# Moments product of a two-layer interaction network on four row strips of 32 rows

## The diff under test

The moments product takes four strips of 32 rows, two samples each, in place of two of 64. The block diagonal is 2 x 40 = 80 wide, each strip writes a PSUM bank of its own for all four sub-blocks, and ScalarE copies the four banks with one instruction a chunk. The diagonal is filled with two instructions a tile in place of four.

```diff
-HALVES = 2
-HALF = P // HALVES
-HALF_SAMPLES = HALF // DIM
+STRIPS = 4
+STRIP = P // STRIPS
+STRIP_SAMPLES = STRIP // DIM
...
-        diag = sb("diag", [P, TILE_SUBS, HALF_SAMPLES, MOMENTS])
+        diag = sb("diag", [P, TILE_SUBS, STRIP_SAMPLES, MOMENTS])
...
-        mom_ps = ctx.enter_context(nc.psum_tensor("mom_ps", [P, MOM_ROUNDS, HALVES, 512], F32))
+        mom_ps = ctx.enter_context(nc.psum_tensor("mom_ps", [P, STRIPS, 512], F32))
...
-        MOM = HALF_SAMPLES * MOMENTS
+        MOM = STRIP_SAMPLES * MOMENTS
...
-            def store_moments(c, k, r):
-                act.wait_ge(mom_sum, HALVES * (MOM_ROUNDS * c + r + 1))
-                first = (k % TILE_CHUNKS * SUBS + r * MOM_SUBS) * SUB_SAMPLES
-                dst = moments[:, k // TILE_CHUNKS, :, first:first + MOM_SUBS * SUB_SAMPLES]
-                nc.scalar.copy(dst.rearrange("p m (j h b) -> p m j h b", j=MOM_SUBS, h=HALVES),
-                               mom_ps[:, r, :, :MOM_SUBS * MOM].rearrange("p h (j b m) -> p m j h b", j=MOM_SUBS, m=MOMENTS)
+            def store_moments(c, k):
+                act.wait_ge(mom_sum, STRIPS * (c + 1))
+                dst = moments[:, k // TILE_CHUNKS, :, k % TILE_CHUNKS * CHUNK:(k % TILE_CHUNKS + 1) * CHUNK]
+                nc.scalar.copy(dst.rearrange("p m (j h b) -> p m j h b", j=SUBS, h=STRIPS),
+                               mom_ps[:, :, :SUBS * MOM].rearrange("p h (j b m) -> p m j h b", j=SUBS, m=MOMENTS)
                                ).then_inc(mom_done, 1)
...
                         if g == MOMENTS_AT and before:
-                            for r in range(MOM_ROUNDS):
-                                store_moments(c - 1, k1, r)
+                            store_moments(c - 1, k1)
...
-                        if k % TILE_CHUNKS == 0 and DIAGONAL_AT <= g and not (is_last(s) and k == CHUNKS):
+                        if k % TILE_CHUNKS == 0 and g - DIAGONAL_AT in range(STRIP_SAMPLES) and not (is_last(s) and k == CHUNKS):
                             fill_diagonal(2 * s + k // TILE_CHUNKS, g - DIAGONAL_AT)
...
-                pe.wait_ge(diag_done, HALF_SAMPLES * (tile + 1))
-                at_least(pe, mom_done, MOM_ROUNDS * c)
-                for r in range(MOM_ROUNDS):
-                    for i in range(MOM_SUBS):
-                        j = r * MOM_SUBS + i
-                        for h in range(HALVES):
-                            half = slice(h * HALF, (h + 1) * HALF)
-                            last = mm(mom_ps[:, r, h, i * MOM:(i + 1) * MOM], x1_sb[half, k % 2, j * OUT:(j + 1) * OUT],
-                                      diag[half, k % TILE_CHUNKS * SUBS + j, :, :], start=True, stop=True)
-                            if i == MOM_SUBS - 1:
-                                last.then_inc(mom_sum, 1)
+                pe.wait_ge(diag_done, STRIP_SAMPLES * (tile + 1))
+                at_least(pe, mom_done, c)
+                for j in range(SUBS):
+                    for h in range(STRIPS):
+                        strip = slice(h * STRIP, (h + 1) * STRIP)
+                        last = mm(mom_ps[:, h, j * MOM:(j + 1) * MOM], x1_sb[strip, k % 2, j * OUT:(j + 1) * OUT],
+                                  diag[strip, k % TILE_CHUNKS * SUBS + j, :, :], start=True, stop=True)
+                        if j == SUBS - 1:
+                            last.then_inc(mom_sum, 1)
```

More of the change, by code:

```diff
@@ L65 @@
 PAIR_BUFS = 4
-MOM_SUBS = 2
-MOM_ROUNDS = SUBS // MOM_SUBS
 MOMENTS_AT = 2
@@ L137, in tower @@
         ident_sb = sb("ident_sb", [P, P])
-        mask_sb = sb("mask_sb", [P, HALF_SAMPLES])
+        mask_sb = sb("mask_sb", [P, STRIP_SAMPLES])
         ids_sb = sb("ids_sb", [P, TILES, FIELDS], I32)
@@ L181, in tower @@
         look_ps = turn_bank[:, :].rearrange("p (f c) -> p f c", f=LOOKS)
-        mom_banks = [mom_ps[:, r, h, :] for r in range(MOM_ROUNDS) for h in range(HALVES)]
+        mom_banks = [mom_ps[:, h, :] for h in range(STRIPS)]
         first_turn_ps = [bank.rearrange("p (d b) -> p d b", b=TILE) for bank in (turn_bank[:, :], cin1_ps[1][:, :], *mom_banks[:2])]
-        MOM = HALF_SAMPLES * MOMENTS
+        MOM = STRIP_SAMPLES * MOMENTS
         top_halves = [top_ps[:, j, :] for j in range(2)]
@@ L375, in read_rows @@
                 act.wait_ge(x0t_written, 16 * (tile + 1))
-                at_least(act, diag_done, HALF_SAMPLES * tile)
+                at_least(act, diag_done, STRIP_SAMPLES * tile)
                 act.dma_start(x0t[:, :, :], turned_rows[bass.ds(tile, 1)].rearrange(
@@ L391, in store_x1 @@
                 act.wait_ge(pairs_used, GROUPS * (c + 1))
-                at_least(act, mom_sum, HALVES * MOM_ROUNDS * (c - 1))
+                at_least(act, mom_sum, STRIPS * (c - 1))
                 nc.scalar.copy(x1_sb[:, k % 2, :], cin1_ps[k % 2][:, :]).then_inc(x1_done, 1)
-            def store_moments(c, k, r):
-                act.wait_ge(mom_sum, HALVES * (MOM_ROUNDS * c + r + 1))
-                first = (k % TILE_CHUNKS * SUBS + r * MOM_SUBS) * SUB_SAMPLES
-                dst = moments[:, k // TILE_CHUNKS, :, first:first + MOM_SUBS * SUB_SAMPLES]
-                nc.scalar.copy(dst.rearrange("p m (j h b) -> p m j h b", j=MOM_SUBS, h=HALVES),
-                               mom_ps[:, r, :, :MOM_SUBS * MOM].rearrange("p h (j b m) -> p m j h b", j=MOM_SUBS, m=MOMENTS)
+            def store_moments(c, k):
[3 more added lines that the diff above has]
+                               mom_ps[:, :, :SUBS * MOM].rearrange("p h (j b m) -> p m j h b", j=SUBS, m=MOMENTS)
                                ).then_inc(mom_done, 1)
@@ L406, in fill_diagonal @@
                 act.wait_ge(x0t_loaded, 16 * (tile + 1))
-                at_least(act, mom_sum, HALVES * MOM_ROUNDS * TILE_CHUNKS * tile)
+                at_least(act, mom_sum, STRIPS * TILE_CHUNKS * tile)
                 nc.scalar.mul(diag[:, :, i, 0:FIELDS], x0t[:, :, :], mask_sb[:, i:i + 1]).then_inc(diag_done, 1)
             def store_sums(s, t):
-                act.wait_ge(mom_done, MOM_ROUNDS * TILE_CHUNKS * (2 * s + t + 1))
+                act.wait_ge(mom_done, TILE_CHUNKS * (2 * s + t + 1))
                 nc.scalar.copy(res_sb[:, 0, t * TILE:(t + 1) * TILE], moments[:, t, FIELDS, :]).then_inc(res_done, 1)
@@ L504, in _ @@
             store_x1(c, CHUNKS - 1)
-            for r in range(MOM_ROUNDS):
-                store_moments(c, CHUNKS - 1, r)
+            store_moments(c, CHUNKS - 1)
             store_sums(N_SUPER - 1, 1)
@@ L571, in _ @@
             nc.vector.tensor_copy(diag[:, :, :, FIELDS],
-                                  mask_sb[:, :].unsqueeze(1).to_broadcast([P, TILE_SUBS, HALF_SAMPLES])).then_inc(ones_ready, 1)
+                                  mask_sb[:, :].unsqueeze(1).to_broadcast([P, TILE_SUBS, STRIP_SAMPLES])).then_inc(ones_ready, 1)
             dve.wait_ge(dense_split, 1)
@@ L646, in cin2 @@
                     if m == 0:
-                        pe.wait_ge(mom_done, MOM_ROUNDS * TILE_CHUNKS * (2 * s + t + 1))
+                        pe.wait_ge(mom_done, TILE_CHUNKS * (2 * s + t + 1))
                         at_least(pe, res_done, 2 * (2 * s + t))
@@ L744, in _ @@
             pe.wait_ge(y_done, end)
-            pe.wait_ge(mom_done, MOM_ROUNDS * N_SUPER * CHUNKS)
+            pe.wait_ge(mom_done, N_SUPER * CHUNKS)
             for o in range(HID1 // P):
@@ L803 @@
         "low_const": np.tile(np.arange(LOW, dtype=np.int32), (P, 1)),
-        "mask_const": (np.arange(P)[:, None] % HALF // DIM == np.arange(HALF_SAMPLES)).astype(np.float32),
+        "mask_const": (np.arange(P)[:, None] % STRIP // DIM == np.arange(STRIP_SAMPLES)).astype(np.float32),
     }
```

## The program it belongs to

```python
def _cin(inputs, weights):            # inputs: (2048, 39, 16)
    X0 = inputs
    Xi = inputs
    res = []
    for W in weights:                 # (39*39, 128) and (39*128, 128)
        mi = Xi.shape[1]
        z = jnp.einsum('bmd,bnd->bdmn', X0, Xi)
        z = z.reshape(z.shape[0], z.shape[1], M0 * mi)
        Xi = jnp.einsum('bdp,po->bod', z, W)
        res.append(Xi)
    res = jnp.concatenate(res, axis=1)
    return jnp.sum(res, axis=-1)      # (2048, 256)

h = jnp.concatenate([z, dense_ctx], axis=1)   # z: the result of _cin
h = jnp.maximum(h @ W_top1 + b_top1, 0.0)     # (272, 512)
h = jnp.maximum(h @ W_top2 + b_top2, 0.0)     # (512, 256)
y = h @ W_top3
```

## The kernel as it stood

| what | value |
|---|---|
| median of 3 runs | 847.96 us (847.25 to 849.99) |
| the profiled execution | 846.92 us, span of the core 845.1 us |
| granted TensorE clock, mean | 0.987 of full speed |
| PE busy | 758.6 us (90%), 6560 instructions |
| DVE busy | 349.6 us (41%) |
| ACT busy | 304.9 us (36%) |
| POOL busy | 560.1 us (66%) |
| PE busy from 200 to 400, 400 to 600, 600 to 800 us | 200.00 us of 200 in each |
| ACT busy in the same stretches | 78.48, 82.59 and 75.90 us |
| chain that ended last, by engine | PE 76%, POOL 17%, issue 5%, DMA 1%, ACT 1% |
| chain, PE lines | L623 40%, L650 16%, L638 8% |

### Profiler output for the unedited kernel

How to read it: one execution, slowest core, us unless ns; L and a number is a source line. 1 busy time by engine, 2 the same in 40 slices (tenths; PEclk the granted TensorE clock), 3 DMA queues, 4 the chain that set the end, 5 groups by cost and what they waited for, 6 DMA issues and landing times.

```text
span 845.1 us, 17094 instructions
## 1 busy us (share of the span) xinstructions
PE 758.6 (90%) x6560; PEld 721.5 (85%) x6560; DVE 349.6 (41%) x502; ACT 304.9 (36%) x491; POOL 560.1 (66%) x564
## 2 busy tenths in 40 slices
PE   0017588998999999999999999999999999999998
PEld 0017578997999999999999999999999999999987
DVE  2105335363544444454545444454545354444320
ACT  2122322334444434253443444342534434443222
POOL 6777777777777777777777777777777777500000
PEclk9999789999999999999999999999999999999999
DMA  8325353635454554537354545445363545433200
GB/s 249 66 28 127 82 89 106 109 105 83 117 92 118 95 111 110 96 99 106 100 91 118 85 121 95 110 108 94 103 102 99 88 121 89 120 78 103 81 1 1
DMA packets 125393, 82.29 MB, mean 97 GB/s; under 512 B 85674, under 2 KB 94898, under 8 KB 125172
## 3 DMA queue, kind: packets, MB, share of 16 engines
q1 hardware_dynamic: 41348, 66.39, 26.7%
q10 hardware_dynamic: 66048, 10.23, 10.7%
q0 software_dynamic: 17920, 4.62, 8.6%
HBM read 19.15 MB, written 5.12 MB: 29 GB/s over the span
## 4 chain that ended last, share of the span: by engine, by line
PE 76%; POOL 17%; issue 5%; DMA 1%; ACT 1%; DVE 0%; ACTq 0%
PE cin_ps L623 40%; POOL emb L339 17%; PE cin_ps L650 16%; PE mom_ps L638 8%; PE turn_bank L664 3%; PE turn_bank L673 3%; PE turn_bank L601 3%; PE turn_bank L609 1%; PE turn_bank L680 1%; PE mom_ps L762 0%; DMA ids_sb<-in_ids 0%; PE turn_bank L665 0%; DMA emb<-in_tbl,ids_sb 0%; ACT moments L400 0%; PE cin_ps L754 0%
## 5 line engine op out<-in xcount | busy, mean ns | idle before, releaser
L339 POOL DMA_INDIRECT emb<-in_tbl,ids_sb x560 | 559.9, 1000 | 174.0 <-issue 170.4
L623 PE MATMUL cin_ps<-w_sb,pairs 117*128 117x128 f32 (+1 forms) x3584 | 466.4, 278 | 13.4 <-DVE pairs L530 13.4
L623 PEld LDWEIGHTS cin_ps<-w_sb,pairs 117*128 117x128 f32 (+1 forms) x3584 | 435.0, 194 | 22.1 <-issue 13.9
L530 DVE TENSOR_TENSOR pairs<-cols,slots 117x512 f32<-117x512 f32 (+1 forms) x256 | 177.1, 692 | 334.0 <-PE cin_ps L623 254.4
L650 PE MATMUL cin_ps<-moments,w_sb 128*128 128x128 f32 x1248 | 193.6, 279 | 0.0
L530 DVE TENSOR_TENSOR pairs<-slots 117x512 f32<-117x512 f32 x192 | 133.6, 697 | 109.6 <-PE cin_ps L623 105.2
L650 PEld LDWEIGHTS cin_ps<-moments,w_sb 128*128 128x128 f32 x1248 | 163.7, 191 | 7.9 <-issue 7.9
L400 ACT COPY moments<-mom_ps 128x640 f32<-128x640 f32 x128 | 82.3, 695 | 165.4 <-PE mom_ps L638 161.4
L638 PE MATMUL mom_ps<-diag,x_sb 64*128 64x160 f32 x1024 | 87.4, 310 | 6.5 <-ACT x_sb L394 6.5
L364 ACT COPY rows<-emb 128x468 f32<-128x468 f32 x64 | 60.6, 1001 | 74.6 <-DMA emb<-in_tbl,ids_sb 74.6
L601 PE MATMUL turn_bank<-ident_sb,rows 128*117 128x128 f32 x244 | 39.5, 287 | 52.6 <-ACT rows L364 49.7
(11 more groups left out here) (49 smaller groups left out, 159.6 us busy)
## 6 DMA issues: line engine op xcount, KB each, us to landing
slots<-cols SPq DMA_DIRECT2D x704, 78.0 KB
emb<-in_tbl,ids_sb POOLq DMA_INDIRECT x560
turned_rows<-rows ACTq DMA_DIRECT2D x16, 312.0 KB
x0t<-turned_rows ACTq DMA_DIRECT2D x16, 312.0 KB
wide_ids<-in_looked_ids SPq DMA_DIRECT2D x16, 256.0 KB, 3.6
w_sb<-in_w SPq DMA_DIRECT2D x1, 2496.0 KB, 16.5
moments<-in_pair_w SPq DMA_DIRECT2D x1, 819.0 KB
top1a_sb<-in_w_top1a SPq DMA_DIRECT2D x1, 512.0 KB, 15.7
```

What stands on the lines that cost most here:

```text
L339: pool.indirect_dma_start(out=emb[:, s % 2, t, f * DIM:(f + 1) * DIM], out_offset=None, in_=tables[f], in_offset=bass.IndirectOffsetOnAxis ...
L530: nc.vector.tensor_tensor(pairs[:r, nk % PAIR_BUFS, :], slot[a][:r], slot[b][:r], ALU.mult).then_inc(pairs_done, 1)
L623: last = mm(cin1_ps[k % 2][:, j * OUT:(j + 1) * OUT], pairs[:r, (GROUPS * k + g) % PAIR_BUFS, j * P:(j + 1) * P], w0_sb[:r, g, :], start=( ...
```

## Timing with the edit

The edit saved 1.2% of the run time.

The kernel after takes 838.07 us (median of 4 runs, 835.6 to 839.35) against 847.61 us (846.34 to 849.99): a ratio of 0.9884, with a 95% interval of 0.9858 to 0.991. The profiled execution took 835.6 us, with a span of 833.7 us, against 845.1 us before: 11.4 us less.

The account below looks back on a forecast made before the run. The prediction took TensorE to bound the kernel from about 200 to 800 us, with GpSimd's gathers setting the pace before. About 848 - 10 + 0.5 gave 838.5 us, put at 839 for possible issue cost, range 829 to 866.

Parts of the forecast that it names:

- The main cause: In TensorE's moments product, the weight load, not the stream of columns, was expected to set the step, at 0.112 us.
- The size of the step: In the moments product, 0.112 us in place of 0.137 us, taken from the wide product's 128-column records.
- The strongest way to slower: In the moments product, loads into four strips go two at a time: plus 36 us, 884 us; slower overall had 0.34.
- The gain a chunk: In the moments product, eight steps save 0.025 us each, 0.20 us a chunk; 52 chunks give 10.4 us.
- ScalarE was off the path: ScalarE loses half its diagonal fills and one of two copies a chunk, without effect on the path.
- The step that failed: At the kernel's end, the single copy waits for the whole product and is nearly twice 0.695 us: plus 0.5 us once.
- The room before the gathers: GpSimd's gathers take 46 us a tile against about 47 us on TensorE: up to 1 us a tile can be saved.

## Review

### Why the prediction was right, and which of its terms were off

The prediction was 839 us, within 829 to 866, with faster as the likeliest outcome at 0.54. The kernel took 838.07 us in place of 847.61. Its range and its chances don't fit together, though: slower had 0.34, and the one way to slower that it names gives 884 us, which lies outside the range.

In what follows a chunk is 32 samples, and four chunks are a tile. The product is the moments product of a chunk; a step of it is one matmul record in every strip, side by side, and a product has eight.

**The main cause was called rightly.** The gain is in TensorE's moments product, because the step now lasts as long as the load of 128 weight columns instead of the stream of 160 moving ones. The steps went from 0.137 to 0.115 us and the product from 1.28 to 1.06 us a chunk. Three runs and their traces show it. With the two strips of before and only 80 of the 160 columns the step was 0.112 us and the kernel took 836.05 us. With four strips and only 64 weight columns the step fell to 0.072 us. With four strips and all of ScalarE's old work put back the step stayed at 0.114 us and the kernel took 834.55 us, so the gain isn't ScalarE's saved work. The step with eight instructions fell to 0.072 us, so their issue doesn't hold it either. One thing is argued and not shown: half the weight columns are also half the outputs, so that the shorter step could come from these; the load records themselves fell from 187 to 132 ns. From the tenth chunk's product to the last, the traces say it more sharply than the totals:

| kernel | step | tenth to last product |
|---|---|---|
| before | 0.137 us | 629.07 us |
| after | 0.115 us | 617.62 us |
| after, ScalarE's work put back | 0.114 us | 617.74 us |
| after, last copy shared with VectorE | 0.114 us | 618.11 us |
| before, 80 of 160 columns | 0.112 us | 617.63 us |
| after, 64 of 128 weight columns | 0.072 us | 615.26 us |

The kernel with the shared last copy has the same middle part as the kernel after and differs by 0.5 us, so smaller differences between these traces say nothing.

**The size of the step was a bound taken as a value.** The prediction had 0.112 us from another product, in which a record streams 128 columns and loads 128. That shows only that a load needs at most as much, and a shorter load would have given a shorter step. That the load is as long as its bound was not shown before; the runs with 0.112 and 0.115 us for 80 moving columns show it, and here the prediction had some luck.

**The load is as long for 32 rows as for 64.** The records have a mean of 188 and 187 ns for 128 columns; the median over the whole trace is 187 ns for 128 columns and 132 ns for 64. The difference of 55 ns for 64 columns gives an estimate of 110 ns for 128, close to the step that was measured. The Trainium skill, TensorE: Matmul & The Clock Gate, section LDWEIGHTS (loading the stationary operand), says that a load costs by its columns and not by its rows, about P / 1.2 ns for P columns. Worked out from it for 128 columns, an estimate is 107 ns, and this case's steps of 0.112 to 0.115 us lie a little above it.

**The strongest way to slower did not occur.** It was that loads into four strips go only two at a time, for 884 us. It would have made a step 0.224 us long, and the step measured 0.115 us. In the kernel after, the four matmuls of a step start together, and eight loads of 183 ns are under way in a stretch of 40 ns. The Trainium skill, TensorEngine Tiling (Array Packing), section Key Properties, says that different tiles can load weights and multiply in parallel; the trace agrees for four strips of 32 rows.

**The gain a chunk was right in size, for a slightly incomplete reason.** 0.20 us on 52 chunks, 10.4 us, was forecast. 0.212 us on 54 chunks, 11.45 us, was measured. All eight steps were priced at 0.025 us; the seven distances saved only 0.022 us each, and the first step, 332 instead of 400 ns, saved 0.07 us.

**ScalarE was off the path, as forecast.** 29.6 us more of its work (307.7 against 278.1 us busy) changed the long middle part by 0.1 us.

**The step that failed is the end.** The prediction added 0.5 us for the single copy. In the two traces the end grew by 1.90 us. The copy's share was about right: from the start of the last product to the first matmul that waits for the copy it took 2.64 instead of 2.32 us, as the copy is 0.53 us longer and the product 0.22 us shorter. Nearly all of the rest came from TensorE's clock. TensorE had waited 0.84 us before the last product and 1.51 us behind it. Then, over 812 to 816 us, the clock was granted at 0.57 of full speed, so for the most part at the lower of its two levels (1.2 and 2.4 GHz), and the last 78 matmuls took 10.38 instead of 8.87 us. The prediction had no such term. It is no fixed price either: with ScalarE's old work put back into the kernel after, the 78 matmuls took 8.87 us behind an even longer wait, 1.57 us. What decides it stays open.

**The start moved too, and whether by the change is open.** The profiled runs got their gathered rows at 190.2 and 192.1 us. The tenth product began at 191.11, 191.62 and 191.74 us with four strips, at 193.59 and 193.25 us with two, but at 194.08 us with four strips and half the weight columns. The 1.85 us is part of the 11.4 us between the two spans, and no run shows it to be a gain of the change. The two parts that went unforeseen in the traces, -1.85 us at the start and +1.90 us at the end, of which 0.5 us was forecast, cancel. That is luck.

**The room before the gathers was used up.** The prediction said that up to 1 us a tile can be saved before the gathers on GpSimd bind. In the middle part a tile took 629.07 / 54 x 4 = 46.6 us before and 45.7 us after, and the gathers take (557.9 us busy + 174.0 us idle before them) / 16 = 45.7 us. The product with half the weight columns shows what lies beyond: it saved 0.35 us more a chunk on TensorE, 19 us in 54 chunks, and 2.4 us of it arrived. It was 0.02 us a chunk as long as the gathers ran, and 0.24 us a chunk behind them. The chain that ended last was 68% GpSimd there, against 17% in the kernel after.

### What to carry to other kernels

With row strips that ran side by side here, a step cost the longer of the moving stream and one weight load. Narrower strips shortened only the stream: the 160 columns cut in half saved a sixth and not a half of the step, because the load of 128 columns stood at about 0.112 us. Before asking for more from the engine that binds, compare its time for a unit of work with that of the next engine (45.7 against 45.7 us a tile after this change). A trace of a kernel with still less work on the first engine tells whether anything is left to win: here it was 2.4 of 19 us.

### What the runs showed that was not expected

- Doubling the records of the product to 2048, with eight instructions (four loads, four matmuls) in a step, costs next to nothing: 0.115 against 0.112 us for a step with four. With 64 weight columns eight instructions went through in 0.072 us, 9 ns each.
- Behind the short wait near the end, TensorE's clock fell in two of six traces (the 78 matmuls took 10.38 and 9.96 us) and not in four (8.87 us each). The waits were 1.51 and 1.06 us in the first two, and 0.96, 1.11, 1.51 and 1.57 us in the others.
